# Feed-forward stage of a two-layer gated cross-attention block: elementwise passes over three rows instead of two

## The chip, the cores and the metric

One Trainium2 chip, all 8 NeuronCores, one launch. Each core has TensorE (matmuls), VectorE, ScalarE and GpSimd (elementwise work) and queues for transfers, among them that of SyncE (SP). The metric is the device time in microseconds (us) of the slowest core, the median over runs. All eight cores run the same program.

## The reference, cut to what matters

The block has two cross-attentions and two feed-forward layers over 32 sequences of 100 rows and 256 columns. The change touches the first feed-forward layer only. It fake-quantises its activations with one scale for the whole tensor each time, so that every such step needs a maximum over all 3200 rows before the next can begin:

```
def act_qdq(x):
    scale = jnp.maximum(jnp.max(jnp.abs(x)) / qmax, 1e-12)
    return jnp.clip(jnp.round(x / scale), -qmax - 1.0, qmax) * scale

def fixed_qdq_u16(x):
    return jnp.clip(jnp.round(x * 65536.0), 0.0, 65535.0) / 65536.0

x = act_qdq(x)
up = act_qdq(x @ lpbq_dequant(w_up).T)
gate = act_qdq(x @ lpbq_dequant(w_gate).T)
sig = fixed_qdq_u16(jax.nn.sigmoid(gate))
gate = act_qdq(gate * sig)
o = act_qdq(gate * up)
return o @ lpbq_dequant(w_down).T
```

## The kernel before, in words

Since the maxima run over all rows, each core computes this layer's `gate` and `up` for all 32 sequences (`stage_ffn`, from L1115); only its own four sequences of `o` go on. Activations lie transposed: 128 partitions hold columns of the hidden dimension, FC = 6 rows of tiles make up its 768, and the 3200 sequence rows lie along the free dimension in NG = 8 groups of GT = 400. `gate` and `up` are each [128, 6, 3200] fp32 in SBUF, so that two neighbouring rows of a tile lie 3200 elements apart.

The stage runs in this order:

1. Gate products. TensorE multiplies group by group into PSUM (L73, six banks), ScalarE's `out` (L1219) copies pairs of banks into `gate`, VectorE's `maxima` (L1305) reduces each group of 2400 elements.
2. A serial chain over one value: reduction, spread over partitions by TensorE, scale and reciprocal (L1350 to L1354).
3. Up products, and beside them the gated pass. ScalarE and VectorE work through `gate` in chunks. A chunk is two rows of one group: `PER` = 3 chunks a group, `CH` = 24 in all, each N = 800 elements (L1130 to L1132). For chunk k: the integers `gi` (multiplied by the inverse scale, written as int16) come from ScalarE (L1229) or from VectorE (`integers_of_gate`, L1324), as `gi_by_act` (L1161) says: ScalarE takes chunks 0 to 2 and then every third. ScalarE writes the magnitudes `ga` (L1231, from the second group on) and then the sigmoid over the chunk in place (L1234). VectorE's `gated` (L1326) issues the integers of chunk k + 1, turns the sigmoid into 16-bit integers `sq` (L1331), and multiplies `gi` by `sq` back into `gate` in `product` (L1308). For the first PER chunks the product and its maximum are two instructions (L1311, L1313); after that one instruction does both (L1316, with the trace's short accumulator read behind it). ScalarE's list interleaves one `out` of the up products with one `sigmoid`; VectorE's puts `maxima` of a group behind that group's chunks.
4. A second serial chain for two scales (L1372 to L1381).
5. The last pass. ScalarE writes the integers `go` of every gate chunk (L1258) and `uo` of every second up chunk (L1260); VectorE writes the other `uo` (L1385) and multiplies the two (L1316, the first group into `o_own`, the rest over `up`).
6. A third serial chain (L1392 to L1398). Then a barrier ends the stage, and `stage_own` does the second half of the block for the core's own sequences.

The integers live in `places`: nine runs of N elements in tiles that are dead by then (three in the weights `t_w_gate`, three in `t_w_up`, one in `o_own`) and in a tile of its own, `c_ints` (two). In the gated pass `gi`, `ga` and `sq` are rings of three; in the last pass `go` and `uo` are rings of RING = 4, and ScalarE and VectorE wait on `o_ready` before they write a place again. All these places are contiguous, so an int16 destination is one run of 800 elements, while its source in `gate` or `up` is two rows of 400.

What sets the order is written out by hand: each engine's list is in program order, and semaphores hold an instruction and all behind it on its engine. On SP's queue, the transfer of the bias rows waits until the last up product is done (L1176).

Of the kernel before, what the change touches and what calls it, by code (L numbers as in the profile page):

```python
# [16 lines left out]
I16 = mybir.dt.int16  # L17
U16 = mybir.dt.uint16
ALU = mybir.AluOpType
ACT = mybir.ActivationFunctionType  # L20
# [10 lines left out]
FC = FF // 128  # L31
BL = 32
G = 4
NG = B // G
GT = G * T
# [27 lines left out]
def wait_from_one(eng, semaphore, value):  # L63

    if value > 0:
        eng.wait_ge(semaphore, value)
# [1048 lines left out]
def stage_ffn(nc, ap, dram, keep, ffw, w_gate, xnT, up, split, gate, o_own, sc, late, early, early_loaded):  # L1115
# [3 lines left out]
    with ExitStack() as ctx:  # L1119
        sb = lambda n, s, d=F32: ctx.enter_context(nc.sbuf_tensor("c_" + n, s, d))  # L1120
        sem = ctx.enter_context(semaphores(nc, "c_"))
        cols = lambda t: slice(GT * t, GT * (t + 1))
# [4 lines left out]
        xq = lambda g, part: split[part][:, :, cols(g)]  # L1127
        w_up = [late[:, n * FC * D:(n + 1) * FC * D] for n in range(2)]
        P_ = ctx.enter_context(nc.psum_tensor("c_P", [128, 8, 512], F32))
        PER, N = FC // 2, 2 * GT  # L1130
        CH = PER * NG
        chunk = lambda y, k: y[:, 2 * (k % PER):2 * (k % PER) + 2, cols(k // PER)]  # L1132

        own_ints = sb("ints", [128, 2 * N], I16)
        places = [t[:, b * N:(b + 1) * N] for t, n in ((ffw["w_gate"][:, :].bitcast(I16), 3),
                                                       (ffw["w_up"][:, :].bitcast(I16), 3), (own_ints[:, :], 2),
                                                       (o_own[:, :, :].rearrange("p c n -> p (c n)").bitcast(I16), 1))
                  for b in range(n)]
        pair = lambda t: t.rearrange("p (c n) -> p c n", c=2)

        gi, ga, sq = [pair(t) for t in places[:3]], [pair(t) for t in places[3:6]], [pair(t.bitcast(U16)) for t in places[6:]]

        RING = 4
        go, uo = [pair(t) for t in places[:RING]], [pair(t) for t in places[RING:2 * RING]]
        loaded = [sem(f"loaded{t}") for t in range(NG)]
        down_high, down_low = sem("down_high"), sem("down_low")
        BANKS = 6
# [10 lines left out]
        BY_DVE, BY_ACT = range(2)  # L1158
        turn = lambda k: k % 2

        gi_by_act = lambda k: k < PER or k % PER == 0  # L1161
        gi_by = lambda act, k: sum(gi_by_act(n) == act for n in range(k + 1))

        with nc.Block() as block:
# [43 lines left out]
            @block.scalar  # L1208
            def _(act):
                def high(t):  # L1210
                    act.wait_ge(xi_ready, t + 1)
                    nc.scalar.copy(xq(group(0, t), 0), x(group(0, t))).then_inc(x_high, 1)

                def out(phase, t, m):

                    j = FIRST * phase + FC * t + m

                    act.wait_ge(mm, FIRST + FC * (t + 1) if phase and m else j + 2)
                    nc.scalar.activation((gate, up)[phase][:, m:m + 2, cols(group(phase, t))], P_[:, j % BANKS:j % BANKS + 2, 0:GT],  # L1219
                                         ACT.Abs if phase and t else ACT.Copy, scale=sc["scale"][:, 0:1]).then_inc(out_ready, 1)  # L1220

                def sigmoid(k):
                    u = k % 3
                    if k == 0:
                        act.wait_ge(gate_scaled, 1)

                    wait_from_one(act, gs_ready, k - 2)
                    if gi_by_act(k):
                        nc.scalar.activation(gi[u], chunk(gate, k), ACT.Copy, scale=sc["inv"][:, 1:2]).then_inc(gi_act, 1)  # L1229
                    if k >= PER:  # L1230
                        nc.scalar.activation(ga[u], chunk(gate, k), ACT.Abs, scale=sc["inv"][:, 1:2]).then_inc(ga_ready, 1)  # L1231
                        act.wait_ge(ga_ready, k - PER + 1)
                    act.wait_ge(gi_act if gi_by_act(k) else gi_dve, gi_by(gi_by_act(k), k))
                    nc.scalar.activation(chunk(gate, k), gi[u], ACT.Sigmoid, scale=sc["scale"][:, 1:2]).then_inc(sg_ready, 1)  # L1234

                high(0)
                high(1)
                for t in range(NG):
                    for m in range(0, FC - 2, 2):
                        out(0, t, m)  # L1240
                    if t + 2 < NG:
                        high(t + 2)
                    out(0, t, FC - 2)
                    if t == 1:
                        nc.scalar.copy(w_up[0][:, :], ffw["w_up"][:, :]).then_inc(w_high, 1)
                for t in range(NG):
                    for j in range(PER):
                        out(1, t, 2 * j)
                        if t > 0:
                            sigmoid(PER * (t - 1) + j)  # L1250
                    if t == 1:
                        nc.scalar.copy(w_gate[0][:, :], ffw["w_down"][:, :]).then_inc(down_high, 1)
                for j in range(PER):
                    sigmoid(PER * (NG - 1) + j)
                act.wait_ge(both_scaled, 1)
                for k in range(CH):
                    wait_from_one(act, o_ready, k - RING + 1)
                    nc.scalar.activation(go[k % RING], chunk(gate, k), ACT.Copy, scale=sc["inv"][:, 3:4]).then_inc(go_ready, 1)  # L1258
                    if turn(k) == BY_ACT:
                        nc.scalar.activation(uo[k % RING], chunk(up, k), ACT.Copy, scale=sc["inv"][:, 2:3]).then_inc(uo_act, 1)  # L1260

            @block.vector
            def _(dve):
# [44 lines left out]
                def product(k, left, right, sizes, own, ready, maxed_):  # L1308

                    if k < PER:  # L1310
                        dve.tensor_tensor(own, left, right, ALU.mult).then_inc(ready, 1)  # L1311
                        dve.wait_ge(ready, k + 1)
                        dve.tensor_reduce(sc["stat2"][:, k:k + 1], own, mybir.AxisListType.XY, ALU.max,  # L1313
                                          apply_absolute_value=True).then_inc(maxed_, 1)
                    else:
                        dve.tensor_tensor_reduce(own, sizes, right, 1.0, 0.0, ALU.mult, ALU.max,  # L1316
                                                 sc["stat2"][:, k:k + 1]).then_inc(ready, 1)

                def integers_of_gate(k):
                    if k < CH and not gi_by_act(k):  # L1320

                        wait_from_one(dve, sg_ready, k - 2)
                        wait_from_one(dve, gs_ready, k - 2)
                        dve.tensor_scalar(gi[k % 3], chunk(gate, k), sc["inv"][:, 1:2], None, ALU.mult).then_inc(gi_dve, 1)  # L1324

                def gated(k):  # L1326
                    u = k % 3
                    integers_of_gate(k + 1)
                    dve.wait_ge(sg_ready, k + 1)
                    wait_from_one(dve, gs_ready, k - 2)  # L1330
                    dve.tensor_scalar(sq[u], chunk(gate, k), 65536.0, 65535.0, ALU.mult, ALU.min).then_inc(sq_ready, 1)  # L1331
                    if k >= PER:
                        dve.wait_ge(ga_ready, k - PER + 1)
                    dve.wait_ge(sq_ready, k + 1)
                    product(k, gi[u], sq[u], ga[u], chunk(gate, k), gs_ready, gs_max)

                integers(0)
                low(0)
# [41 lines left out]
                dve.sem_inc(both_scaled, 1)  # L1380
                then(dve.tensor_scalar(sc["unit"][:, 1:2], sc["scale"][:, 3:4], sc["scale"][:, 2:3], None, ALU.mult))  # L1381
                for k in range(CH):
                    wait_from_one(dve, o_ready, k - RING + 1)
                    if turn(k) == BY_DVE:
                        dve.tensor_scalar(uo[k % RING], chunk(up, k), sc["inv"][:, 2:3], None, ALU.mult).then_inc(uo_dve, 1)  # L1385
                    dve.wait_ge((uo_dve, uo_act)[turn(k)], k // 2 + 1)
                    dve.wait_ge(go_ready, k + 1)
                    product(k, uo[k % RING], go[k % RING], uo[k % RING],
                            o_own[:, 2 * k:2 * k + 2, :] if k < PER else chunk(up, k), o_ready, o_max)
                dve.wait_ge(o_max, PER)  # L1390
                dve.wait_ge(o_ready, CH)
                dve.tensor_reduce(sc["part"][:, 4:5], sc["stat2"][:, 0:CH], AX_X, ALU.max).then_inc(part_max, 1)  # L1392
# [554 lines left out]
def program(nc, ap, out):  # L1947
# [9 lines left out]
    with ExitStack() as ctx:  # L1957
        sb = lambda n, s, d=F32: ctx.enter_context(nc.sbuf_tensor(n, s, d))
# [2 lines left out]
                "neg_half": sb("neg_half", [128, 4]), "gates": sb("gates", [128, 4]), "absmax": sb("absmax", [128, B])}  # L1961
        with ExitStack() as ffn:
            sbf = lambda n, s, d=F32: ffn.enter_context(nc.sbuf_tensor(n, s, d))
            sc = {"stat": sbf("stat", [128, 2, NG]), "stat2": sbf("stat2", [128, FC // 2 * NG]), "unit": sbf("unit", [128, 3]),
                  "part": sbf("part", [128, 5]), "max": sbf("max", [128, 5]), "scale": sbf("scale", [128, 5]),
                  "inv": sbf("inv", [128, 5])}
            ffw = {n: sbf("t_" + n, [128, FC * D]) for n in ("w_down", "w_gate", "w_up")}
# [20 lines left out]
            o_own = sbf("o_own", [128, FC, GT])  # L1988
# [72 lines left out]
```

## Time and profile before

| | us |
|---|---|
| three timed runs, median | 647.15 |
| lowest and highest of them | 645.8 and 650.17 |
| profiled execution, span of its slowest core (core 7) | 643.1 |
| spans of the eight cores in it | 639.7 to 643.1 |
| VectorE busy in it | 467.4 (73%) |
| ScalarE busy in it | 422.5 (66%) |
| TensorE matmuls busy in it | 487.2 (76%) |

For the profiled execution the profile gives its span from the first to the last instruction; the timed runs also hold what lies around the span. The difference to their median is 4.05 us. The shares of busy time are means over stages with different limits, so they don't tell what bounds the stage that is changed; its own stretches do. Times of the rows below are us from the span's start. An instruction's successor on the same engine can start a little before its end; where steps are added up, the distance from start to start counts.

### The profile page before, as it was taken

What the parts mean: (1) busy time and instruction counts of PE and PEld (TensorE: products, weight loads), DVE (VectorE), ACT (ScalarE), POOL (GpSimd) and SP (SyncE); (2) the same over time, 40 slices, a digit from 0 to 9 for tenths busy, and PEclk for the clock granted to TensorE, in tenths of its full rate; (3) what the DMA queues carried; (4) which work ended last, traced back from release to release, by engine and by line L of the source; (5) the groups of instructions that cost most, each with busy time, mean ns of one, the idle gap of its engine ahead of it and who ended that gap; (6) DMA issues with size and microseconds to landing.
All of it is one profiled execution on the core that took longest, in us unless ns stands there. A gap on an engine that the chain in (4) does not pass through costs nothing. (4 is left out here: it accounts for less than half of the span.)

```text
span 643.1 us, 13468 instructions; the slowest of 8 cores (639.7 to 643.1 us)
## 1 busy us (share of the span) xinstructions
PE 487.2 (76%) x4835; PEld 416.9 (65%) x4835; DVE 467.4 (73%) x1095; ACT 422.5 (66%) x747; POOL 173.5 (27%) x225
## 2 busy tenths in 40 slices
PE   2748998889999999889964999978810017688884
PEld 2736887778888887767744999967600017356662
DVE  4626798988787878666654674599998975687962
ACT  4325877777878787776632554699996965277560
POOL 2313236676667767212230000000000002060000
PEclk9786999999999999999995999999965559659996
DMA  5799878877776756613346000010051026577000
GB/s 152 150 195 168 211 154 192 206 157 170 138 164 134 172 114 158 135 43 91 90 100 203 13 1 0 1 42 2 0 118 55 0 34 118 97 124 138 8 8 13
DMA packets 48108, 65.42 MB, mean 102 GB/s; under 512 B 15494, under 2 KB 44523, under 8 KB 46091
## 3 DMA queue, kind: packets, MB, share of 16 engines
q1 hardware_dynamic: 46555, 63.29, 45.3%
q10 hardware_dynamic: 1488, 1.29, 0.7%
q8 instruction: 39, 0.64, 0.5%
q14 instruction: 26, 0.21, 0.2%
HBM read 46.57 MB, written 17.95 MB: 100 GB/s over the span
## 5 line engine op out<-in xcount | busy, mean ns | idle before, releaser
L933 DVE TENSOR_REDUCE b_S<-b_S 100x8 f32<-100x800 f32 x64 | 63.7, 995 | 28.5 <-PE b_S L548 28.5
L745 ACT CAST b_qs<-b_ST 16x400 bf16<-16x400 f32 x128 | 55.8, 482 | 41.2 <-PE b_ST L575 40.5
L73 PE MATMUL c_P<-up,late 128*128 128x400 f32 x288 | 56.5, 349 | 9.5 <-ACT up L1219 9.5
L754 ACT ACTIVATE b_p<-b_ST 100x400 f32<-100x400 f32 x128 | 57.2, 499 | 5.3 <-PE b_ST L548 4.5
L73 PEld LDWEIGHTS c_P<-up,late 128*128 128x128 f32 x288 | 51.3, 188 | 14.5 <-ACT up L1219 10.4
L1926 POOL TENSOR_TENSOR h_rstd<-h_ve,neg_half 100x1 f32<-100x1 f32 x4 | 2.6, 642 | 205.7 <-DVE h_ve L109 205.7
L73 PE MATMUL c_P<-up,w_gate_high 128*128 128x400 f32 x192 | 52.2, 354 | 4.4 <-DVE up L1300 4.4
L545 PE MATMUL b_S<-b_pad_rhs,ones_ident 101*100 101x400 bf16 x128 | 44.1, 345 | 8.8 <-issue 8.8
L1091 POOL TENSOR_TENSOR b_rstd<-b_ve,neg_half 100x1 f32<-100x1 f32 x32 | 17.8, 557 | 112.0 <-DVE b_ve L994 112.0
L548 PEld LDWEIGHTS b_S<-b_ks,b_qs 96*100 96x100 bf16 x512 | 43.5, 130 | 6.3
L548 PEld LDWEIGHTS b_ST<-b_qs,b_ks 112*100 112x100 bf16 x512 | 43.0, 128 | 6.3
L78 PE MATMUL c_P<-ident,part 128*128 128x128 f32 x5 | 1.9, 422 | 58.4 <-DVE part L1392 35.4
L548 PE MATMUL b_S<-b_ks,b_qs 96*100 96x100 bf16 x512 | 45.9, 213 | 0.1
L548 PE MATMUL b_ST<-b_qs,b_ks 112*100 112x100 bf16 x512 | 45.3, 211 | 0.0
L545 PE MATMUL b_ST<-causal_rhs,b_pad_lhs 101*100 101x400 bf16 x128 | 43.7, 341 | 0.0
L1833 DVE CUSTOM_DVE_ANT_0 h_biased<-h_S,late 100x361 f32<-100x361 f32 x64 | 32.3, 527 | 13.2 <-PE h_S L1564 12.3
L73 PEld LDWEIGHTS c_P<-up,w_gate_high 128*128 128x128 f32 x192 | 36.9, 196 | 4.7 <-DVE up L1300 4.6
L78 PEld LDWEIGHTS c_P<-ident,part 128*128 128x128 f32 x5 | 0.8, 182 | 59.4 <-DVE part L1392 35.8
L1219 ACT ACTIVATE gate<-c_P,scale 128x800 f32<-128x800 f32 x24 | 22.3, 929 | 24.1 <-PE c_P L73 24.1
L73 PE MATMUL c_P<-up,w_gate_low 128*128 128x400 f32 x96 | 33.9, 353 | 0.0
L1761 ACT ACTIVATE h_p<-h_p 121x600 f32<-121x600 f32 x24 | 16.9, 704 | 17.3 <-DVE h_p L1852 17.1
L597 PE MATMUL b_O<-b_p,b_va 100*17 100x100 f32 x1024 | 28.2, 251 | 0.0
(329 smaller groups left out, 1581.5 us busy)
## 6 DMA issues: line engine op xcount, KB each, us to landing
b_qs<-scratch_q SPq DMA_DIRECT2D x16, 400.0 KB, 8.1
scratch_k<-b_kp SPq DMA_DIRECT2D x8, 600.0 KB, 6.3
b_ks<-scratch_k SPq DMA_DIRECT2D x8, 600.0 KB, 7.5
scratch_q<-b_qp SPq DMA_DIRECT2D x7, 600.0 KB, 4.1
b_ks<-scratch_k SPq DMA_DIRECT2D x8, 400.0 KB, 8.9
b_qs<-scratch_q SPq DMA_DIRECT2D x16, 200.0 KB, 5.4
scratch_xn1T<-xnT SPq DMA_DIRECT2D x28, 100.0 KB
up<-scratch_xn1T SPq DMA_DIRECT2D x7, 400.0 KB, 7.5
```

The lines of the kernel that those rows point to most:

```text
L73: last = nc.tensor.matmul(out, left[a](c), right[b](c), start=(n == 0), stop=(n == len(terms) - 1))
L78: return nc.tensor.matmul(out, in_, ident, start=True, stop=True, is_transpose=True)
L545: nc.tensor.matmul(out[0:T, 0:4 * T], lhs, rhs[:, :, :].rearrange("p a n -> p (a n)"), start=True, stop=False, skip_group_check=True)
L548: last = nc.tensor.matmul(out[0:T, j * T:(j + 1) * T], left(heads + j), right(heads + j), start=False, stop=True, skip_group_check=True)
L597: last = nc.tensor.matmul(OP[r:r + DV, g * T:(g + 1) * T], va[t // G % VSLOTS][0:T, t % G, head, :], p[2 * h + j // QUARTER][:, j % QUARTE ...
L745: nc.scalar.copy(qs[t // G % 2][STACK:ROWS, HALF * h + 4 * b:HALF * h + 4 * b + 4, t % G * T:(t % G + 1) * T], ST[(4 * t + 2 * h) % len(ST ...
L754: nc.scalar.activation(p[r][:, :, :].rearrange("p j n -> p (j n)"), ST[n % len(ST)][0:T, 0:4 * T], ACT.Exp).then_inc(p_ready, 1)
L933: dve.tensor_reduce(top.rearrange("p (a j) -> p a j", a=2), SC[:, :, 0:4 * T].rearrange("p a (j n) -> p a j n", n=T), AX_X, ALU.max)\
L1091: pool.tensor_tensor(rstd[:, :], ve[:, :], keep["neg_half"][0:T, 0:1], ALU.pow).then_inc(pow1, 1)
L1219: nc.scalar.activation((gate, up)[phase][:, m:m + 2, cols(group(phase, t))], P_[:, j % BANKS:j % BANKS + 2, 0:GT], ACT.Abs if phase and t ...
L1761: nc.scalar.activation(p[i % NP][:, :, :], p[i % NP][:, :, :], ACT.Exp).then_inc(p_ready, 1)
L1833: dve.tensor_tensor_reduce(biased[j % 2][:, :], SC[j % 2][:, 0:S], bias[0:T, HALF * h + j, 0:S], 1.0, -3.0e38, ALU.add, ALU.max, top[h][:, ...
```

## The change

The chunks become three rows of 400 instead of two: `R = 3`, so PER = 2, CH = 16 and N = 1200. `places` become eight contiguous runs of 1200 (two in `t_w_gate`, two in `t_w_up`, four in `o_own`), and the tile of its own goes. `gi` and `ga` stay rings of three, `sq` becomes a ring of two. ScalarE takes the gate integers of chunks 0, 1 and then every fourth. In ScalarE's list the pairs of `out` stay three a group, and a sigmoid stands behind the first two of them. In the last pass the rings go: chunk k's integers lie in the words of gate chunk k - 2, which is dead by then (`spent`; `go` in the first half of each row, `uo` in the second), and for k < 2 in the first four places. So their destination is three rows of 400 int16 elements, 6400 such elements apart. The waits on `o_ready` become waits on `go_ready` for the second last chunk. Everything else, the matmuls, the chains and the transfers, stays.

```diff
-        PER, N = FC // 2, 2 * GT
+        R = 3
+        PER, N = FC // R, R * GT
         CH = PER * NG
-        chunk = lambda y, k: y[:, 2 * (k % PER):2 * (k % PER) + 2, cols(k // PER)]
-        own_ints = sb("ints", [128, 2 * N], I16)
-        places = [t[:, b * N:(b + 1) * N] for t, n in ((ffw["w_gate"][:, :].bitcast(I16), 3),
-                                                       (ffw["w_up"][:, :].bitcast(I16), 3), (own_ints[:, :], 2),
-                                                       (o_own[:, :, :].rearrange("p c n -> p (c n)").bitcast(I16), 1))
-                  for b in range(n)]
-        pair = lambda t: t.rearrange("p (c n) -> p c n", c=2)
-        gi, ga, sq = [pair(t) for t in places[:3]], [pair(t) for t in places[3:6]], [pair(t.bitcast(U16)) for t in places[6:]]
-        RING = 4
-        go, uo = [pair(t) for t in places[:RING]], [pair(t) for t in places[RING:2 * RING]]
+        chunk = lambda y, k: y[:, R * (k % PER):R * (k % PER) + R, cols(k // PER)]
+        places = [t[:, b * N:(b + 1) * N].rearrange("p (c n) -> p c n", c=R)
+                  for t in (ffw["w_gate"][:, :].bitcast(I16), ffw["w_up"][:, :].bitcast(I16),
+                            o_own[:, :, :].rearrange("p c n -> p (c n)").bitcast(I16)) for b in range(t.shape[1] // N)]
+        RING = 3
+        gi, ga, sq = places[:RING], places[RING + 1:2 * RING + 1], [places[n].bitcast(U16) for n in (RING, 2 * RING + 1)]
+        def spent(k, half):
+            if k < 2:
+                return places[2 * half + k]
+            words = gate[:, :, :].bitcast(I16)
+            first = 2 * GT * ((k - 2) // PER) + half * GT
+            return words[:, R * (k % PER):R * (k % PER) + R, first:first + GT]
+        go, uo = [[spent(k, half) for k in range(CH)] for half in range(2)]
...
-        gi_by_act = lambda k: k < PER or k % PER == 0
+        gi_by_act = lambda k: k < PER or k % 4 == 0
...
 def sigmoid(k):
-                    wait_from_one(act, gs_ready, k - 2)
+                    wait_from_one(act, gs_ready, k - RING + 1)
...
-                    for j in range(PER):
+                    for j in range(FC // 2):
                         out(1, t, 2 * j)
-                        if t > 0:
+                        if t > 0 and j < PER:
                             sigmoid(PER * (t - 1) + j)
...
 for k in range(CH):
-                    wait_from_one(act, o_ready, k - RING + 1)
+                    wait_from_one(act, go_ready, k - 1)
...
 def gated(k):
-                    wait_from_one(dve, gs_ready, k - 2)
-                    dve.tensor_scalar(sq[u], chunk(gate, k), 65536.0, 65535.0, ALU.mult, ALU.min).then_inc(sq_ready, 1)
+                    wait_from_one(dve, gs_ready, k - 1)
+                    dve.tensor_scalar(sq[k % 2], chunk(gate, k), 65536.0, 65535.0, ALU.mult, ALU.min).then_inc(sq_ready, 1)
...
 for k in range(CH):
-                    wait_from_one(dve, o_ready, k - RING + 1)
+                    wait_from_one(dve, go_ready, k - 1)
```

## Rows read from the trace of the kernel before

**Rows 1.** Stretches: length, busy PE, PEld, DVE, ACT, POOL (instructions), clock, DMA share, GB/s
```profile
352.00:404.00 52.00, 52.00 (x287) 51.99 (x286) 32.40 (x25) 27.94 (x31) 0.00 (x0) 1.00 0.05 17
...
426.00:475.00 49.00, 34.23 (x168) 29.64 (x168) 45.84 (x68) 47.52 (x55) 0.00 (x0) 0.97 0.12 29
475.00:487.00 12.00, 0.00 (x0) 0.00 (x0) 10.94 (x19) 7.54 (x9) 0.00 (x0) 0.50 0.62 159
487.00:523.00 36.00, 0.69 (x2) 0.29 (x2) 34.19 (x68) 30.81 (x36) 0.00 (x0) 0.50 0.01 4
```
**Rows 2.** Order of time on ScalarE, one group of the gated pass: start, us, line, operation
```profile
441.62 0.95 ACT L1229 ACTIVATE t_w_gate<-gate,inv 128x800 int16<-128x800 f32 x1
442.47 0.95 ACT L1231 ACTIVATE t_w_up<-gate,inv 128x800 int16<-128x800 f32 x1
443.46 0.97 ACT L1234 ACTIVATE gate<-t_w_gate,scale 128x800 f32<-128x800 int16 x1
444.33 0.91 ACT L1219 ACTIVATE up<-c_P,scale 128x800 f32<-128x800 f32 x1
445.14 0.95 ACT L1231 ACTIVATE t_w_up<-gate,inv 128x800 int16<-128x800 f32 x1
...
450.49 0.95 ACT L1229 ACTIVATE t_w_gate<-gate,inv 128x800 int16<-128x800 f32 x1
```
**Rows 3.** Order of time on VectorE, the same group
```profile
442.58 2.65 DVE L1305 TENSOR_REDUCE stat<-up 128x1 f32<-128x2400 f32 x1
445.14 0.63 DVE L1324 TENSOR_SCALAR t_w_gate<-gate,inv 128x800 int16<-128x800 f32 x1
445.69 0.57 DVE L1331 TENSOR_SCALAR c_ints<-gate 128x800 uint16<-128x800 f32 x1
446.40 0.99 DVE L1316 CUSTOM_DVE_ANT_0 gate<-t_w_up,c_ints 128x800 f32<-128x800 int16 x1
...
447.32 0.63 DVE L1324 TENSOR_SCALAR t_w_gate<-gate,inv 128x800 int16<-128x800 f32 x1
...
451.45 2.65 DVE L1305 TENSOR_REDUCE stat<-up 128x1 f32<-128x2400 f32 x1
```
**Rows 4.** VectorE where the gated pass begins and ends
```profile
415.24 0.58 DVE L1331 TENSOR_SCALAR c_ints<-gate 128x800 uint16<-128x800 f32 x1 [1.82 <-ACT gate L1234]
...
426.04 1.75 DVE L1365 TENSOR_TENSOR w_gate_low<-t_w_down,w_gate_high 128x1536 fp32r<-128x1536 f32 x1
...
486.50 0.08 DVE L1316 DVE_READ_ACCUMULATOR2_ANT stat<- 128x1 f32 x1
```
**Rows 5.** VectorE in the last pass
```profile
489.77 0.64 DVE L1385 TENSOR_SCALAR t_w_up<-up,inv 128x800 int16<-128x800 f32 x1
490.53 0.99 DVE L1311 TENSOR_TENSOR o_own<-t_w_up,t_w_gate 128x800 f32<-128x800 int16 x1
...
492.46 0.98 DVE L1311 TENSOR_TENSOR o_own<-t_w_up,t_w_gate 128x800 f32<-128x800 int16 x1
...
500.38 0.63 DVE L1385 TENSOR_SCALAR c_ints<-up,inv 128x800 int16<-128x800 f32 x1
501.04 0.99 DVE L1316 CUSTOM_DVE_ANT_0 up<-c_ints,t_w_gate 128x800 f32<-128x800 int16 x1
...
522.85 0.08 DVE L1316 DVE_READ_ACCUMULATOR2_ANT stat<- 128x1 f32 x1
```
**Rows 6.** Groups by line and form, VectorE, one tensor source in SBUF
```profile
L1331 DVE TENSOR_SCALAR c_ints<-gate 128x800 uint16<-128x800 f32 x16 | 9.1, 571 | 2.2 <-ACT gate L1234 2.2
...
L1295 DVE TENSOR_SCALAR up<-up 128x800 f32<-128x800 f32 x8 | 4.6, 578 | 0.3
...
L1810 DVE TENSOR_SCALAR t_w_gate<-xnT 128x512 f32<-128x512 f32 x1 | 0.4, 422 | 0.0
```
**Rows 7.** Groups by line and form, ScalarE, two casts
```profile
L1212 ACT CAST up<-up 128x800 fp32r<-128x800 f32 x8 | 6.8, 855 | 10.2 <-DVE up L1295 10.2
...
L1245 ACT CAST late<-t_w_up 128x1536 fp32r<-128x1536 f32 x1 | 1.5, 1474 | 0.0
```

More of the change, by code:

```diff
@@ L1222, in sigmoid @@
                 def sigmoid(k):
-                    u = k % 3
+                    u = k % RING
                     if k == 0:
                         act.wait_ge(gate_scaled, 1)
-                    wait_from_one(act, gs_ready, k - 2)
+                    wait_from_one(act, gs_ready, k - RING + 1)
                     if gi_by_act(k):
@@ L1256, in _ @@
                 for k in range(CH):
-                    wait_from_one(act, o_ready, k - RING + 1)
-                    nc.scalar.activation(go[k % RING], chunk(gate, k), ACT.Copy, scale=sc["inv"][:, 3:4]).then_inc(go_ready, 1)
+                    wait_from_one(act, go_ready, k - 1)
+                    nc.scalar.activation(go[k], chunk(gate, k), ACT.Copy, scale=sc["inv"][:, 3:4]).then_inc(go_ready, 1)
                     if turn(k) == BY_ACT:
-                        nc.scalar.activation(uo[k % RING], chunk(up, k), ACT.Copy, scale=sc["inv"][:, 2:3]).then_inc(uo_act, 1)
+                        nc.scalar.activation(uo[k], chunk(up, k), ACT.Copy, scale=sc["inv"][:, 2:3]).then_inc(uo_act, 1)
             @block.vector
@@ L1320, in integers_of_gate @@
                     if k < CH and not gi_by_act(k):
-                        wait_from_one(dve, sg_ready, k - 2)
-                        wait_from_one(dve, gs_ready, k - 2)
-                        dve.tensor_scalar(gi[k % 3], chunk(gate, k), sc["inv"][:, 1:2], None, ALU.mult).then_inc(gi_dve, 1)
+                        wait_from_one(dve, sg_ready, k - RING + 1)
+                        wait_from_one(dve, gs_ready, k - RING + 1)
+                        dve.tensor_scalar(gi[k % RING], chunk(gate, k), sc["inv"][:, 1:2], None, ALU.mult).then_inc(gi_dve, 1)
                 def gated(k):
-                    u = k % 3
+                    u = k % RING
                     integers_of_gate(k + 1)
                     dve.wait_ge(sg_ready, k + 1)
-                    wait_from_one(dve, gs_ready, k - 2)
-                    dve.tensor_scalar(sq[u], chunk(gate, k), 65536.0, 65535.0, ALU.mult, ALU.min).then_inc(sq_ready, 1)
+                    wait_from_one(dve, gs_ready, k - 1)
+                    dve.tensor_scalar(sq[k % 2], chunk(gate, k), 65536.0, 65535.0, ALU.mult, ALU.min).then_inc(sq_ready, 1)
                     if k >= PER:
@@ L1334, in gated @@
                     dve.wait_ge(sq_ready, k + 1)
-                    product(k, gi[u], sq[u], ga[u], chunk(gate, k), gs_ready, gs_max)
+                    product(k, gi[u], sq[k % 2], ga[u], chunk(gate, k), gs_ready, gs_max)
                 integers(0)
@@ L1382, in _ @@
                 for k in range(CH):
-                    wait_from_one(dve, o_ready, k - RING + 1)
+                    wait_from_one(dve, go_ready, k - 1)
                     if turn(k) == BY_DVE:
-                        dve.tensor_scalar(uo[k % RING], chunk(up, k), sc["inv"][:, 2:3], None, ALU.mult).then_inc(uo_dve, 1)
+                        dve.tensor_scalar(uo[k], chunk(up, k), sc["inv"][:, 2:3], None, ALU.mult).then_inc(uo_dve, 1)
                     dve.wait_ge((uo_dve, uo_act)[turn(k)], k // 2 + 1)
                     dve.wait_ge(go_ready, k + 1)
-                    product(k, uo[k % RING], go[k % RING], uo[k % RING],
-                            o_own[:, 2 * k:2 * k + 2, :] if k < PER else chunk(up, k), o_ready, o_max)
+                    product(k, uo[k], go[k], uo[k],
+                            o_own[:, R * k:R * k + R, :] if k < PER else chunk(up, k), o_ready, o_max)
                 dve.wait_ge(o_max, PER)
@@ L1963, in program @@
             sbf = lambda n, s, d=F32: ffn.enter_context(nc.sbuf_tensor(n, s, d))
-            sc = {"stat": sbf("stat", [128, 2, NG]), "stat2": sbf("stat2", [128, FC // 2 * NG]), "unit": sbf("unit", [128, 3]),
+            sc = {"stat": sbf("stat", [128, 2, NG]), "stat2": sbf("stat2", [128, FC // 3 * NG]), "unit": sbf("unit", [128, 3]),
                   "part": sbf("part", [128, 5]), "max": sbf("max", [128, 5]), "scale": sbf("scale", [128, 5]),
```

## The prediction

> **What bounds the kernel now.** I read the busy shares of the stages first, then the order of time of ScalarE and VectorE in the feed-forward stage, then the groups by line and form. The stage ends in a serial seam: nothing of the next stage overlaps it, so what the stage gains or loses moves the end by as much. Only two stretches of it are touched: the gated pass beside the up products (from about 412 to 486.5 us) and the last pass (489.8 to 522.9 us).
>
> In the busy shares [rows 1] the reader is to see that from 426 to 475 us ScalarE works 47.52 of 49 us and VectorE 45.84, while TensorE works 34.23; from 487 to 523 VectorE works 34.19 of 36. In order of time, one group of 400 columns takes ScalarE from one integer pass to the next, 441.62 to 450.49 = 8.87 us, without a gap [rows 2]. VectorE takes the same 8.87 us (442.58 to 451.45) [rows 3], of which its own steps, listed next, fill 8.56 (2.56 + 2 x 0.545 + 3 x 0.715 + 3 x 0.92). So ScalarE bounds the gated pass, with VectorE 3% behind it. In the last pass the steps of VectorE fill the whole stretch (worked out below, [rows 5]); it bounds that one.
>
> **The steps that I use**, start to start at 800 elements. ScalarE [rows 2]: integers 0.85, magnitudes 0.99 (the sigmoid waits for their end), sigmoid 0.87, output of the product 0.81. VectorE [rows 3]: integers 0.545, sigmoid's integers 0.715 (the product waits for their end), product 0.92, maxima over 2400 elements 2.56.
>
> **Larger passes.** The change turns 24 chunks of 800 elements into 16 of 1200. Elements stay; a third of the fixed costs goes. What 400 more elements cost, by engine:
> - ScalarE: a cast of 1536 elements takes 1.474 and one of 800 takes 0.855 [rows 7], 0.84 ns an element; so +0.33.
> - VectorE, two tensor sources or a reduction: 0.99 us at 800 and 2.65 at 2400 [rows 3], or 1.04 ns an element; so +0.42.
> - VectorE, one tensor source (integers, sigmoid's integers: all TENSOR_SCALAR): 0.571 at 800 and 0.422 at 512 [rows 6], 0.52 ns an element, half of the former. These run at a fast rate. At that rate +0.21; at the rate of two sources the whole pass costs 0.42 + 0.42 = 0.83 more than now (1.40 us instead of 0.571).
>
> **Which of the two ends for the one-source passes.** This decides the case. In all fast rows both sides fall into two equal halves: two rows of 400 onto one run of 800 (L1331) or onto two rows (L1295), a run onto a run (L1810) [rows 6]. Two elements per step are had where two streams, each of one half, can run side by side. After the change the source is three rows of 400 in gate, 3200 elements apart, and the destination in the gated pass one run of 1200 (contiguous places): the middle of the source lies inside its second row, and the halves of the two sides don't correspond (two rows and one row against 600 and 600). No row of this trace has an odd number of rows on either side, so this is my inference from what the fast rows have in common. I take the slow end, +0.83, for these. For the last pass's integers in dead gate chunks both sides are three rows of 400; streams of two rows and of one would correspond, and the longer one (800 elements) would take 800 x 1.04 = 0.83 where 400 x 1.04 = 0.42 were taken: +0.42, the middle; bounds +0.21 and +0.83.
>
> The Trainium skill (VectorE: DVE Perf Modes, "What auto-detection actually checks") says it as a rule: the two-port mode is taken for a single source if source and destination lie in SBUF "with outermost non-unit dims both even or equal". By it three rows onto one run fall to one element per step, and three rows onto three keep the mode; the fast rows above agree with it, and no run here shows an odd count yet. With the rule the time comes out as in the sum below, without it as in the first rival.
>
> **The gated pass.** VectorE's list after the change, from the first sigmoid's integers: 11 integer passes (chunks 2 to 15 without 4, 8 and 12, which ScalarE takes) x (0.545 + 0.83 = 1.38) = 15.2; 16 of the sigmoid's integers x (0.715 + 0.83 = 1.55) = 24.8; the first two chunks multiply and reduce apart, 2 x (1.93 now, 490.53 to 492.46 [rows 5], + 2 x 0.42 = 2.77) = 5.5; 14 products x 1.34 = 18.8; 7 maxima x 2.56 = 17.9; one weight split, 1.7 of its 1.75 [rows 4]. Sum 83.9. It starts at 415.24 [rows 4] + 0.65 (ScalarE's first integers and first sigmoid are each a third longer) = 415.9, and ends at 499.8; before, it ends at 486.58. So +13.2. Per two groups VectorE then needs 3 x 1.38 + 4 x 1.55 + 4 x 1.34 + 2 x 2.56 = 20.8, or 10.4 a group. ScalarE needs 6 x 0.81 + 1.19 + 4 x 1.32 + 4 x 1.20 = 16.1, or 8.05, and will wait: VectorE alone is the bound. TensorE needs 36 matmuls a group at 0.181 us (52.00 us for 287 [rows 1]) = 6.5.
>
> With the fast rate the same list is 27 passes x 0.62 = 16.8 shorter: 67.1, ending at 483.0, or -3.6.
>
> The waits: the sigmoid's integers now have two places, so pass k waits for product k - 2, which VectorE itself finished one product earlier: nothing. Behind that wait on VectorE's queue stands product k, and for it wait sigmoid k + 3 (gi and ga keep three places) and the last maximum. The bias transfer on SP's queue waits for the last matmul, which comes some 11 us later; its traffic fills 475 to 487 us (DMA 0.62) and is gone by 487 to 523 (0.01) [rows 1], so it moves into the last pass, and the next stage still finds it landed. Without that room it would cost what is left of it, under 12 us.
>
> **The scalar chain** between the passes (486.50 to 489.77) is unchanged.
>
> **The last pass.** Its list now: 12 integers x 0.66 (500.38 to 501.04), 21 products x 0.92, three chunks with multiplication and reduction apart, 3 x 1.93: 33.1, against 489.77 to 522.93 = 33.16 by the rows [rows 5]. After: 14 products x 1.34 = 18.8; 2 x 2.77 = 5.5; 7 integers x (0.66 + 0.42) = 7.6; the first one, onto a contiguous place, 0.66 + 0.83 + 0.1 for its end = 1.6. Sum 33.5: +0.3 (bounds -1.8, all fast, to +3.2, all slow). ScalarE has 24 x 1.19 = 28.6 here and stays ahead. The ring's wait for o_ready goes, but cost nothing: ScalarE's 36 passes took 30.81 us [rows 1], 0.856 each, which is back to back. The waits put in its place are on go k - 2, an earlier pass of ScalarE that is done by then, and on VectorE behind a product that has waited for go k - 1: nothing either way, on both queues.
>
> **Sum.** +13.2 + 0.3 = +13.5 on the profiled execution's span of 643.1, so 656.6; the median of the runs, 647.15, lies 4.05 above that span, and I carry this over: 660.6 us, 2.1% slower.
>
> **The rivals.**
> - *The fast rate is kept with three rows.* Then -3.6 and -1.8: 641.7 us, faster by 0.8%. For it: all three rows of such passes are fast, whatever their types [rows 6]. Against: all of these have even halves. The price is 0.62 us for each of 27 passes of the gated pass; six slow ones eat its gain, so it decides from the sixth.
> - *Uneven streams everywhere*: the engine cuts two rows and one row also against a contiguous run. Each of the 27 costs +0.42 instead of +0.83, 11.1 less: 649.5 us. Against: then the two sides would be cut at different elements.
> - *TensorE's clock falls in the gated pass.* It holds 1.00 and 0.97 while its pauses are about 1 us, and 0.50 where it idles from 475 on [rows 1]. With ScalarE waiting for VectorE its pauses get longer. At half clock 36 matmuls take 13.0 us, more than 10.4: +2.6 a group on top, for at most six groups 15.6, so up to 676 us. Against: as soon as TensorE is late it is dense again.
> - *ScalarE hides it*: VectorE's idle time, 1.4 us in the whole gated pass, would have to hold 16.8 us. It can't.
>
> **How the numbers follow.** Slow rate (660.6, own range 655 to 667): 0.77, of which TensorE's clock pushes it beyond 668 in 0.04. Fast rate kept: 0.14. Uneven streams or a mixture near it: 0.09. The range from 647 to 668 leaves out the fast case and the far end of the clock's, 0.18. A measurement of this kernel can tell about 1% (6.5 us) from no change. Faster by more: 0.05 (the fast case where its gain comes out a little larger). Within 1%: 0.17 (the rest of it, most of the uneven one). Slower: 0.78.
>
> **What would show it.** Right: L1324's and L1331's successors at 1.40 to 1.46 us for 1200 elements, VectorE without a gap from 416 to about 500 us, the sigmoids of ScalarE waiting for VectorE, and integers of the last pass at 1.05 us save the first at 1.46. Wrong: 0.78 to 0.84 us for these forms (then the forecast fails by 19 us in its main term), or a granted clock of 0.5 between 426 and 490.

## The result and the profile after

The changed kernel takes 660.5 us at the median of its four runs (658.7 to 663.11), the kernel before 647.18 (645.8 to 650.17; one run more than in the table above): a ratio of 1.0208 with a 95% interval of 1.0179 to 1.0236. It is slower, by 13.3 us. The profiled execution has a span of 656.8 us on its slowest core (core 6), 13.7 more than before.

Where the 13.7 us lie can be read from four marks on VectorE that both traces have: the reciprocal that follows the first chain (L1360 here, L1353 before), the reduction that opens the second chain (L1379, L1372), the second chain's reciprocal (L1385, L1378) and the reduction behind the last pass (L1400, L1392). The fences hold these marks in order of time (start, duration, engine, line, operation), first of the kernel before:

```profile
407.30 0.16 DVE L1353 RECIPROCAL inv<-scale 128x1 f32<-128x1 f32 x1
...
486.72 0.16 DVE L1372 TENSOR_REDUCE part<-stat 128x1 f32<-128x8 f32 x1
...
488.96 0.17 DVE L1378 RECIPROCAL inv<-scale 128x2 f32<-128x2 f32 x1
...
523.04 0.18 DVE L1392 TENSOR_REDUCE part<-stat 128x1 f32<-128x24 f32 x1
```

and of the changed kernel:

```profile
408.35 0.16 DVE L1360 RECIPROCAL inv<-scale 128x1 f32<-128x1 f32 x1
...
500.49 0.16 DVE L1379 TENSOR_REDUCE part<-stat 128x1 f32<-128x8 f32 x1
...
502.72 0.17 DVE L1385 RECIPROCAL inv<-scale 128x2 f32<-128x2 f32 x1
...
536.95 0.17 DVE L1400 TENSOR_REDUCE part<-stat 128x1 f32<-128x16 f32 x1
```

| stretch, us | before | after | difference |
|---|---|---|---|
| start of the span to the first mark | 407.30 | 408.35 | +1.05 |
| gated pass, first to second mark | 79.42 | 92.14 | +12.72 |
| second chain | 2.24 | 2.23 | -0.01 |
| last pass, third to fourth mark | 34.08 | 34.23 | +0.15 |
| from there to the end of the span | 120.06 | 119.85 | -0.21 |

The first line is what lies ahead of the gated pass (attention and gate products), which the change leaves alone; it is measured on another core than before. The rest is +12.65, nearly all of it in the gated pass.

The reason stands in the groups by line and form on VectorE, the answer to [rows 6] (busy us, mean ns of one, idle before):

```profile
L1338 DVE TENSOR_SCALAR o_own<-gate 128x1200 uint16<-128x1200 f32 x8 | 11.2, 1396 | 0.0
L1338 DVE TENSOR_SCALAR t_w_up<-gate 128x1200 uint16<-128x1200 f32 x8 | 11.1, 1394 | 2.5 <-ACT gate L1240 2.5
...
L1331 DVE TENSOR_SCALAR t_w_gate<-gate,inv 128x1200 int16<-128x1200 f32 x7 | 10.2, 1455 | 0.0
L1323 DVE CUSTOM_DVE_ANT_0 gate<-o_own,t_w_up 128x1200 f32<-128x1200 int16 x7 | 9.9, 1410 | 1.0 <-DVE t_w_up L1338 0.2
...
L1393 DVE TENSOR_SCALAR gate<-up,inv 128x1200 int16<-128x1200 f32 x7 | 7.3, 1048 | 0.0
...
L1331 DVE TENSOR_SCALAR t_w_up<-gate,inv 128x1200 int16<-128x1200 f32 x4 | 5.8, 1454 | 0.0
...
L1393 DVE TENSOR_SCALAR t_w_up<-up,inv 128x1200 int16<-128x1200 f32 x1 | 1.5, 1464 | 0.0
```

The reader is to see three durations for passes of the same 1200 elements. Three rows of gate onto a contiguous place take 1.394 to 1.396 us (sigmoid's integers) and 1.454 to 1.455 us (integers); the products, with two tensor sources, take 1.41. So these one-source passes have come down to the rate of two sources. The integers of up that go into dead gate chunks, three rows onto three rows, take 1.048; the first one, which goes onto a contiguous place, takes 1.464.

In order of time, VectorE's answer to [rows 3], two groups of the gated pass:

```profile
438.07 2.65 DVE L1312 TENSOR_REDUCE stat<-up 128x1 f32<-128x2400 f32 x1
440.63 1.46 DVE L1331 TENSOR_SCALAR t_w_up<-gate,inv 128x1200 int16<-128x1200 f32 x1
442.00 1.39 DVE L1338 TENSOR_SCALAR t_w_up<-gate 128x1200 uint16<-128x1200 f32 x1
443.54 1.41 DVE L1323 CUSTOM_DVE_ANT_0 gate<-o_own,t_w_up 128x1200 f32<-128x1200 int16 x1
...
444.88 1.46 DVE L1331 TENSOR_SCALAR t_w_gate<-gate,inv 128x1200 int16<-128x1200 f32 x1
...
451.69 1.45 DVE L1331 TENSOR_SCALAR t_w_gate<-gate,inv 128x1200 int16<-128x1200 f32 x1
...
458.80 2.65 DVE L1312 TENSOR_REDUCE stat<-up 128x1 f32<-128x2400 f32 x1
```

From one maximum to the next but one, 438.07 to 458.80, two groups take 20.73 us, 10.4 a group where it was 8.87. From 416.95 to 500.35 us the trace lists no wait of VectorE for another engine. ScalarE, which bounded this pass before, now waits for VectorE's integers. The same view on ScalarE, the answer to [rows 2]:

```profile
447.63 0.91 ACT L1225 ACTIVATE up<-c_P,scale 128x800 f32<-128x800 f32 x1
448.44 1.28 ACT L1237 ACTIVATE o_own<-gate,inv 128x1200 int16<-128x1200 f32 x1
453.24 1.29 ACT L1240 ACTIVATE gate<-t_w_gate,scale 128x1200 f32<-128x1200 int16 x1 [3.51 <-DVE t_w_gate L1331]
454.44 1.73 ACT L1225 ACTIVATE up<-c_P,scale 128x800 f32<-128x800 f32 x2
```

The sigmoid at 453.24 stood 3.51 us for the integers that VectorE issued at 451.69. Over the whole pass the groups of L1240 have 20.3 us of such idle time before them (15.0 and 5.3).

By stretch, the answer to [rows 1] (length, busy us of PE, PEld, DVE, ACT and POOL with instructions, granted clock, DMA share, GB/s):

```profile
426.00:475.00 49.00, 33.37 (x156) 31.65 (x156) 47.84 (x39) 34.87 (x33) 0.00 (x0) 0.90 0.05 14
475.00:500.00 25.00, 3.75 (x12) 3.18 (x12) 24.14 (x22) 14.62 (x14) 0.00 (x0) 0.61 0.45 106
500.00:536.00 36.00, 0.69 (x2) 0.29 (x2) 34.34 (x50) 28.58 (x24) 0.00 (x0) 0.50 0.01 3
```

VectorE is busy 47.84 of 49 us, ScalarE 34.87 where it was 47.52.

### The profile page after: what moved, and what is told of

It is laid out like the page before. It is cut to its first block and busy times, and to the rows that moved or that the text cites. A ratio compares the mean times of both kernels' runs of the same rounds, so it can differ in the third digit from the quotient of the medians.

```text
span 656.8 us, 13356 instructions; the slowest of 8 cores (651.9 to 656.8 us)
## 1 busy us (share of the span) xinstructions
PE 490.5 (75%) x4835; PEld 422.9 (64%) x4835; DVE 482.7 (73%) x1048; ACT 414.3 (63%) x715; POOL 174.1 (27%) x225
## 5 line engine op out<-in xcount | busy, mean ns | idle before, releaser
L73 PE MATMUL c_P<-up,late 128*128 128x400 f32 x288 | 59.5, 368 | 17.2 <-ACT up L1225 17.2
L73 PEld LDWEIGHTS c_P<-up,late 128*128 128x128 f32 x288 | 56.4, 204 | 19.9 <-ACT up L1225 19.6
L1841 DVE CUSTOM_DVE_ANT_0 h_biased<-h_S,late 100x361 f32<-100x361 f32 x64 | 32.4, 528 | 13.7 <-PE h_S L1572 12.5
L1312 DVE TENSOR_REDUCE stat<-gate 128x1 f32<-128x2400 f32 x8 | 21.2, 2652 | 9.5 <-ACT gate L1225 9.5
```

Source lines behind the costliest of these rows:

```text
L73: last = nc.tensor.matmul(out, left[a](c), right[b](c), start=(n == 0), stop=(n == len(terms) - 1))
L1312: dve.tensor_reduce(sc["stat"][:, phase, t:t + 1], (gate, up)[phase][:, :, cols(group(phase, t))], mybir.AxisListType.XY, ALU.max, apply_a ...
L1841: dve.tensor_tensor_reduce(biased[j % 2][:, :], SC[j % 2][:, 0:S], bias[0:T, HALF * h + j, 0:S], 1.0, -3.0e38, ALU.add, ALU.max, top[h][:, ...
```

## The experiments

The theory: VectorE handles two elements per step where a one-source pass can be cut into two streams along the outermost dimension of its walk, on both sides in the same way. Three rows onto one run can't be cut so and go one element per step; three rows onto three rows are cut into two and one, and the longer stream sets the time. Each slow pass stands on VectorE's path with its full cost. The rivals: the number of elements or the places are slow; an odd count is slow by itself; or not VectorE alone but the hand-over between the engines or TensorE's clock sets the pace. The stretch times below are measured between the same marks as above, in one profiled execution of each kernel; ratios are to the kernel before, timed beside it on the same chip, where its median was 646.28 us (first four experiments) and 648.7 us (last two). A ratio can lie some 0.3% off the quotient of these medians.

**Same elements and places, another walk.** One line more, and VectorE's three one-source passes use it (`halves` puts the two halves of a row outermost, the three rows inside):

```diff
+        halves = lambda t: t.rearrange("p c (h n) -> p h c n", h=2)
-  dve.tensor_scalar(gi[k % RING], chunk(gate, k), sc["inv"][:, 1:2], None, ALU.mult).then_inc(gi_dve, 1)
+  dve.tensor_scalar(halves(gi[k % RING]), halves(chunk(gate, k)), sc["inv"][:, 1:2], None, ALU.mult).then_inc(gi_dve, 1)
...
-  dve.tensor_scalar(sq[k % 2], chunk(gate, k), 65536.0, 65535.0, ALU.mult, ALU.min).then_inc(sq_ready, 1)
+  dve.tensor_scalar(halves(sq[k % 2]), halves(chunk(gate, k)), 65536.0, 65535.0, ALU.mult, ALU.min).then_inc(sq_ready, 1)
...
-  dve.tensor_scalar(uo[k], chunk(up, k), sc["inv"][:, 2:3], None, ALU.mult).then_inc(uo_dve, 1)
+  dve.tensor_scalar(halves(uo[k]), halves(chunk(up, k)), sc["inv"][:, 2:3], None, ALU.mult).then_inc(uo_dve, 1)
```

> The changed kernel, but VectorE's 35 one-source passes walk their 1200 elements as two half rows outside, three rows, 200 elements inside, on both sides; same places, same sizes, same waits. Theory (the fast rate needs source and destination to fall into equal halves in their outermost dimension): both sides now have 2 outside, the passes take 0.78 to 0.84 us instead of 1.40 to 1.46 (1.05 in the last pass), the gated pass loses 27 x 0.62 = 16.8 us and the last pass 7 x 0.21 + 0.62 = 2.1, so 660.5 - 18.9 = 641.6 us, 0.8% faster than the kernel before; ScalarE comes close to being the bound, which may give back up to 2 us. Rival 1 (1200 elements, or these places, are what is slow): the passes stay at 1.40 us, 660.5 us. Rival 2 (a third dimension in the walk costs its own time): passes above 0.9 us, between the two.

Measured: 641.17 us, a ratio of 0.9891 (0.9853 to 0.9929). VectorE's groups by line and form in that kernel:

```profile
L1339 DVE TENSOR_SCALAR o_own<-gate 128x1200 uint16<-128x1200 f32 x8 | 6.2, 780 | 0.0
L1339 DVE TENSOR_SCALAR t_w_up<-gate 128x1200 uint16<-128x1200 f32 x8 | 6.2, 778 | 2.5 <-ACT gate L1241 2.5
L1394 DVE TENSOR_SCALAR gate<-up,inv 128x1200 int16<-128x1200 f32 x7 | 5.9, 840 | 0.0
L1332 DVE TENSOR_SCALAR t_w_gate<-gate,inv 128x1200 int16<-128x1200 f32 x7 | 5.9, 837 | 0.0
...
L1394 DVE TENSOR_SCALAR t_w_up<-up,inv 128x1200 int16<-128x1200 f32 x1 | 0.8, 845 | 0.0
```

All 35 passes are fast again: 0.778 to 0.780 and 0.836 to 0.845 us for the same 1200 elements in the same bytes. The gated pass takes 75.49 us (92.14 in the changed kernel, 16.65 less; 16.8 expected) and the last pass 32.37 (1.86 less; 2.1 expected). Rivals 1 and 2 fall: neither the size, nor the places, nor a third dimension of the walk costs anything that shows (0.778 us against the 0.78 that the fast rate would give). This version beats both kernels.

**Three rows onto three rows in the gated pass as well.** The integers get places with a pitch of 408 elements:

```diff
+        PITCH = 408
+        own_ints = sb("ints", [128, R * PITCH], I16)
+        apart = [t[:, b * R * PITCH:(b + 1) * R * PITCH].rearrange("p (c n) -> p c n", c=R)[:, :, 0:GT]
+                 for t, n in ((ffw["w_gate"][:, :].bitcast(I16), 2), (ffw["w_up"][:, :].bitcast(I16), 2), (own_ints[:, :], 1))
+                 for b in range(n)]
-        gi, ga, sq = places[:RING], places[RING + 1:2 * RING + 1], [places[n].bitcast(U16) for n in (RING, 2 * RING + 1)]
+        gi, ga, sq = apart[:RING], places[RING + 1:2 * RING + 1], [t.bitcast(U16) for t in apart[RING:]]
...
-                return places[2 * half + k]
+                return apart[2 * half + k]
```

> The changed kernel, but gi, sq and the first integers of the last pass lie as three rows of 400 at a pitch of 408 instead of as one run of 1200; the source stays three rows at 3200. Theory (three rows onto three are cut as two and one): the 27 passes of the gated pass and the first one of the last take 0.98 to 1.05 us instead of 1.40 to 1.46, 28 x 0.41 = 11.5 us less, 649.0 us, 0.3% slower than the kernel before. Rival 1 (an odd count on either side is slow by itself): 1.40 us, 660.5 us. Rival 2 (what made the last pass's integers faster is their place in gate, not their three rows): 1.40 us, 660.5 us.

Measured: 647.91 us, a ratio of 1.0013 (0.9989 to 1.0038). In its groups by line and form:

```profile
L1343 DVE TENSOR_SCALAR c_ints<-gate 128x1200 uint16<-128x1200 f32 x8 | 7.8, 981 | 0.0
L1343 DVE TENSOR_SCALAR t_w_up<-gate 128x1200 uint16<-128x1200 f32 x8 | 7.8, 978 | 2.5 <-ACT gate L1245 2.5
...
L1336 DVE TENSOR_SCALAR t_w_gate<-gate,inv 128x1200 int16<-128x1200 f32 x7 | 7.3, 1046 | 0.0
...
L1398 DVE TENSOR_SCALAR t_w_up<-up,inv 128x1200 int16<-128x1200 f32 x1 | 1.1, 1053 | 0.0
```

A destination that is no longer one run takes the passes from 1.395 to 0.98 and from 1.455 to 1.045 us, in weight tiles and in a tile of their own, with the source untouched. So an odd count on both sides keeps part of the fast rate, and what the last pass's integers had of it came from their three rows, not from lying in gate; both rivals fall. The gated pass takes 80.88 us, 11.26 less than in the changed kernel (27 x 0.41 = 11.1 expected).

**Fewer slow passes on VectorE.**

```diff
-        gi_by_act = lambda k: k < PER or k % 4 == 0
+        gi_by_act = lambda k: k < PER or k % 2 == 0
```

> The changed kernel, but ScalarE takes the gate integers of every second chunk instead of every fourth: VectorE has 7 such passes instead of 11. Theory (VectorE alone sets the pace of the gated pass): 4 x 1.37 = 5.5 us less, 655.0 us; ScalarE needs 8.65 us a group then and VectorE 9.7, so VectorE stays the bound. Rival (TensorE at the half clock, or the hand-over between the engines, holds the pass): under 2 us less, 658.5 us or more.

Measured: 655.25 us, a ratio of 1.0115 (1.0079 to 1.015). The gated pass takes 86.67 us, 5.47 less than in the changed kernel: four passes of 1.37 us, to 0.01. VectorE alone sets its pace.

**The last pass alone.** The kernel before, with three rows, no ring and dead gate chunks in the last pass only (its own `PER3`, `CH3`, `chunk3`):

```diff
-                for k in range(CH):
-                    wait_from_one(dve, o_ready, k - RING + 1)
+                for k in range(CH3):
+                    wait_from_one(dve, go_ready, k - 1)
                     if turn(k) == BY_DVE:
-                        dve.tensor_scalar(uo[k % RING], chunk(up, k), sc["inv"][:, 2:3], None, ALU.mult).then_inc(uo_dve, 1)
+                        dve.tensor_scalar(uo[k], chunk3(up, k), sc["inv"][:, 2:3], None, ALU.mult).then_inc(uo_dve, 1)
...
```

> The kernel before with the last pass alone taken from the change (16 chunks of three rows, integers in dead gate chunks, no rings); the gated pass keeps two rows. Theory: the last pass takes 33.3 us instead of 33.2, its eight one-source passes at 1.05 us (the first at 1.46) eating what the eight fewer products save; 647.3 us, ratio 1.000. Rival (the integers in gate cost something outside the pass, or the change's loss sits partly here): over 650 us.

Measured: 645.93 us, a ratio of 1.0000 (0.9971 to 1.0029). Its last pass takes 34.23 us between the marks (34.08 before, 34.23 in the changed kernel) and its gated pass 79.41 (79.42). But for the 0.15 us in the last pass, the change's loss sits in the gated pass.

**Half of the cure.** The walk by half rows in the sigmoid's integers alone, the second of the three edits of the first experiment:

```diff
-  dve.tensor_scalar(sq[k % 2], chunk(gate, k), 65536.0, 65535.0, ALU.mult, ALU.min).then_inc(sq_ready, 1)
+  dve.tensor_scalar(halves(sq[k % 2]), halves(chunk(gate, k)), 65536.0, 65535.0, ALU.mult, ALU.min).then_inc(sq_ready, 1)
```

> The changed kernel with the walk by two half rows in the 16 passes of the sigmoid's integers alone; VectorE's integers of gate and up stay as the change has them. Theory (each slow pass costs its 0.62 us on VectorE's path, and they add up): 16 x 0.62 = 9.9 us less than the changed kernel, 650.6 us, 0.5% slower than the kernel before; the integers of gate stay at 1.455 us. Rival (the passes share a cost, such as waits between the engines, so that a part of them gives back less or more than its share): more than 2 us away from that.

Measured: 651.35 us, a ratio of 1.0036 (0.9983 to 1.0089; 1.0053 was expected). The interval doesn't tell this from the kernel before, but the trace does: the sigmoid's integers take 0.776 to 0.777 us, the others stay at 1.454, and the gated pass takes 82.26 us, 9.88 less than in the changed kernel where 9.9 was expected. The passes add up one by one.

**An odd count in the kernel before.** With two rows and 800 elements, the same three passes walk five fifths of a row outside:

```diff
+        fifths = lambda t: t.rearrange("p c (h n) -> p h c n", h=5)
-  dve.tensor_scalar(sq[u], chunk(gate, k), 65536.0, 65535.0, ALU.mult, ALU.min).then_inc(sq_ready, 1)
+  dve.tensor_scalar(fifths(sq[u]), fifths(chunk(gate, k)), 65536.0, 65535.0, ALU.mult, ALU.min).then_inc(sq_ready, 1)
...
```

> The kernel before, with two rows, but VectorE's one-source passes walk their 800 elements as five parts of a row outside, two rows, 80 elements inside, on both sides; same places, sizes and waits. Theory (an odd and equal count outside is cut into three parts and two, and the larger share sets the time): 480 steps instead of 400, 0.08 us more, so 0.654 us for the sigmoid's integers (0.571 before) and 0.713 for the integers (0.630); VectorE's group rises from 8.56 to 8.97 us, a little over ScalarE's 8.87, and the last pass by 12 x 0.08 = 1.0: 647.0 to 649.0 us, within 0.4% of the kernel before. Rival (any odd count outside costs the fast rate, or costs a fixed time): 0.99 us and more, with VectorE's group at 10.6 us and a total above 660 us.

Measured: 649.32 us, a ratio of 1.0031 (0.9994 to 1.0067). In its groups by line and form:

```profile
L1332 DVE TENSOR_SCALAR c_ints<-gate 128x800 uint16<-128x800 f32 x16 | 10.3, 645 | 2.2 <-ACT gate L1235 2.2
L1325 DVE TENSOR_SCALAR t_w_gate<-gate,inv 128x800 int16<-128x800 f32 x14 | 10.0, 712 | 0.0
...
L1332 DVE TENSOR_SCALAR o_own<-gate 128x800 uint16<-128x800 f32 x8 | 5.2, 654 | 0.0
...
L1386 DVE TENSOR_SCALAR t_w_up<-up,inv 128x800 int16<-128x800 f32 x6 | 4.3, 714 | 0.0
```

0.645 to 0.654 us for the sigmoid's integers and 0.711 to 0.714 for the others, where 0.654 and 0.713 were expected. The last pass takes 34.96 us between the marks (34.08 before), 0.88 more where 1.0 was expected. The gated pass takes 80.85 us (79.42 before), 1.43 more. The total lies 0.3 us above the range that was expected in us, and within the 0.4% that was expected beside the kernel before.

Put together, the sigmoid's integers (both their scalars are constants, where the other integers read theirs, `inv`, from SBUF) give one line, if a step is one element of the longer stream:

| walk, source onto destination | elements | steps | us |
|---|---|---|---|
| 2 rows onto one run (before) | 800 | 400 | 0.571 |
| 5 parts onto 5 parts | 800 | 480 | 0.645 to 0.654 |
| 2 half-row parts onto 2 | 1200 | 600 | 0.778 |
| 3 rows onto 3 rows, pitch 408 | 1200 | 800 | 0.980 |
| 3 rows onto one run (the change) | 1200 | 1200 | 1.395 |

From 400 to 1200 steps the time grows by 0.824 us, 1.03 ns a step, and the points between lie within 0.01 us of that line. That the engine really cuts at these places was not seen directly; the durations say that it acts so. Of shapes that lose the fast rate altogether only one was run, three rows onto one run.

## Why the prediction came out

**The decisive term held.** For a one-source pass with three rows on one side and a run on the other the trace of before had no row, and the prediction took the slow end: 1.40 us for the sigmoid's integers and 1.46 for the others. Measured: 1.395 and 1.455. By the Trainium skill (VectorE: DVE Perf Modes, "What auto-detection actually checks") a pass with a single source takes the two-port mode if source and destination lie in SBUF and their outermost counts are both even or equal. The trace agrees: of the five shapes of the table only three rows onto one run (3 against 1200) is neither, and only that one went at one element per step. With the fast rate kept, the first rival, the forecast would have been 641.7 us; the first experiment, which restores that rate and nothing else, measured 641.17.

**The middle value held.** 1.05 us was taken for three rows onto three and 1.048 measured; the uneven cut exists, but only where both sides have it. As the second rival had it, cut against a run too, it didn't come about.

**VectorE as the only bound held.** The list of steps gave 83.9 us from the first sigmoid's integers to the end; the trace has 416.95 to 500.35, 83.4. The later start was put at 0.65 us and is 0.66 (from the first mark 8.60 us, 7.94 before). The term for the gated pass was 13.2 and is 12.7. It was mis-sized by 0.5: the 27 one-source steps are 0.01 us shorter than taken (1.37 and 1.54), and the first two of the sigmoid's integers, whose product is another instruction, need only 1.44 (416.95 to 418.39) instead of 1.55. The last pass was put at +0.3 and is +0.15.

**TensorE's clock: the premise came true, the price did not.** The clock does fall within the gated pass, by stretches, as the third rival had it; its price of 2.6 us a group did not arise. VectorE has no gap that a late up product would explain, and ScalarE's waits behind 416 us are on VectorE. The prediction also named a granted clock of 0.5 between 426 and 490 us as a sign of being wrong; that sign came, at 0.50 from 433 to 439 us for one, and the forecast stood all the same, so it was no good sign. How far the clock fell is told in the last section.

**Missed: the bias transfer.** The prediction let it move into the last pass. The last up product does come some 12 us later (TensorE's last burst ends at 479.88, before at 468.13), but the end of the gated pass has moved by about as much, so the transfer lies as it did: it fills the end of the gated pass (DMA share 0.57 from 480 to 500 us; 0.56 from 468 to 487 before), and its tail lies beside the second chain (0.14 from 500 to 503 and 0.00 after; 0.17 from 487 to 490 and 0.00 after before the change). No term of the sum hung on it.

That the time itself agrees to 0.1 us, 660.6 forecast and 660.5 measured, is luck. By the two oversized terms the span should have come out 0.65 us below its forecast of 656.6; what lies ahead of the first mark, which the change leaves alone and no term held, added 1.05, and the rest took 0.2, which makes 656.8; and the median of the runs then lies 3.7 us above that span and not 4.05. Each of these is less than what single runs differ by (658.7 to 663.11). The agreement of the terms, row by row, is not luck.

## What to carry to other kernels

Before a pass gets larger, look at the shape of its walk: a VectorE pass with one tensor source in SBUF that ran at half a step per element can lose that rate when a count of rows becomes odd on one side while the other side is a plain run, and 27 such passes cost 16.7 us here, where the rest of the change brings 5.6 (first experiment against the kernel before: 75.49 against 79.42 us in the gated pass, 32.37 against 34.08 in the last). The cure costs no byte: walk both sides by two halves of a row first (0.778 instead of 1.395 us). And where the trace of before has no row of a shape, ask what all the fast rows have in common; a new shape that doesn't have it is not to be counted as fast until a run shows it.

## What the runs showed of the hardware that was not expected

TensorE's clock fell within the gated pass, where before it held 1.00 until the last up product was done (426 to 468 us), and the falls cost the kernel nothing. TensorE in order of time in the changed kernel (start, length, matmuls of one stretch, in brackets the idle time before it):

```profile
434.66 8.96 PE L73 MATMUL c_P<-up,late 128*128 128x400 f32 x36 [5.57 <-ACT up L1225]
444.35 6.79 PE L73 MATMUL c_P<-up,late 128*128 128x400 f32 x36 [0.72 <-ACT up L1225]
455.40 8.33 PE L73 MATMUL c_P<-up,late 128*128 128x400 f32 x36 [4.26 <-ACT up L1225]
465.35 6.83 PE L73 MATMUL c_P<-up,late 128*128 128x400 f32 x36 [1.63 <-ACT up L1225]
476.13 3.75 PE L73 MATMUL c_P<-up,late 128*128 128x400 f32 x12 [3.94 <-ACT up L1225]
```

And the stretches around these bursts:

```profile
434.00:444.00 10.00, 8.96 (x36) 8.58 (x36) 9.71 (x9) 8.96 (x9) 0.00 (x0) 0.73 0.14 38
444.00:455.00 11.00, 6.79 (x36) 6.45 (x36) 10.71 (x10) 7.36 (x8) 0.00 (x0) 1.00 0.00 0
455.00:465.00 10.00, 8.33 (x36) 8.00 (x36) 9.71 (x9) 8.63 (x9) 0.00 (x0) 0.83 0.00 1
465.00:476.00 11.00, 6.83 (x36) 6.49 (x36) 10.71 (x10) 7.63 (x9) 0.00 (x0) 1.00 0.00 0
```

A value between 0.50 and 1.00 is the mean of two levels, 1.2 and 2.4 GHz: the granted clock is 0.50 from 433 to 439, 457 to 459 and 477 to 480 us, and 0.99 to 1.00 from 439 to 455 and 460 to 476. The bursts that follow pauses of 5.57, 4.26 and 3.94 us run in part at the lower level: 36 matmuls take 8.96 and 8.33 us, the last 12 take 3.75 (2.40 to 2.47 before). After pauses of 0.72 and 1.63 us the clock is 1.00, and 36 take 6.79 and 6.83. So TensorE pays 2.2 and 1.5 us for the two longer bursts. That the slow VectorE brought this about, by way of ScalarE's waits, agrees with the first experiment: with fast passes only one such burst is left, 8.39 us after a pause of 3.09. The length of the pause alone doesn't settle it: a pause of 2.37 us in the second experiment was followed by 24 matmuls in 4.61 us at 1.00, one of 1.91 us in the third by 36 in 8.32 us at 0.81.

The falls stayed without effect because VectorE needs 10.4 us a group. Whether they would cost time with an engine closer behind, no run here shows.
